# Interleaved destination rows and two issuing queues for the placing DMAs of an attention and expert layer

## The diff under test

Before, the eight dimensions of one copy `k` stood in eight neighbouring rows of `stk`; now dimension `d` of copy `k` stands in row `64 c + 6 d + k`. The contraction sums over the same rows in another order. For chunks 0 and 1, SP issues the 12 placing DMAs of the keys and ScalarE, after the second parts of chunk 1, the 12 of the queries. GpSimd issues the first two loads of `xs` when its scatter has landed, instead of SP. Chunks 2 and 3 are placed by GpSimd as before, in the new rows.

```diff
             for k, which in enumerate((Q_PARTS, K_PARTS)[q]):
                 if which == n + 1:
                     for c in range(2):
-                        r = 64 * c + k * HD
-                        engine.dma_start(stk[r:r + HD, q, :, half * 2 * CT:(half + 1) * 2 * CT],
+                        engine.dma_start(stk[64 * c + k:64 * c + ROWS:PARTS, q, :, half * 2 * CT:(half + 1) * 2 * CT],
                                          part[q][n][64 * c:64 * (c + 1), :]).then_inc(placed[half][q], 16)
...
-            for q in (1, 0):
-                for n, ready in enumerate((first_part, second_part, third_part)):
-                    place_part(sp, q, 0, n, ready)
-            sp.wait_ge(s_scat, 16 * TILES)
-            load_slots(0)
-            load_slots(1)
+            for n, ready in enumerate((first_part, second_part, third_part)):
+                place_part(sp, 1, 0, n, ready)
...
+            pool.wait_ge(s_scat, 16 * TILES)
+            for i in range(2):
+                pool.dma_start(xs[i][:, :, :], slot_rows(xs_dram, i, 2)).then_inc(xs_first[i], 16)
...
                 second_parts(0, chunk)
+                if chunk == 1:
+                    for n, ready in enumerate((first_part, second_part, third_part)):
+                        place_part(act, 0, 0, n, ready)
...
             def rows_T(t):
-                if t % 2 == 0:
-                    pe.wait_ge(xs_loaded[t // 2 % 2], 16 * (t // 4 + 1))
+                if t % 2 == 0 and t < 4:
+                    pe.wait_ge(xs_first[t // 2], 16)
+                elif t % 2 == 0:
+                    pe.wait_ge(xs_loaded[t // 2 % 2], 16 * (t // 4))
```

More of the change, by code:

```diff
@@ L203, in layer_program @@
         xs_loaded = [sem(f"xs_loaded{i}") for i in range(2)]
+        xs_first = [sem(f"xs_first{i}") for i in range(2)]
         xsT_done = sem("xsT_done")
@@ L275, in place_part, with slot_rows @@
                     for c in range(2):
-                        r = 64 * c + k * HD
-                        engine.dma_start(stk[r:r + HD, q, :, half * 2 * CT:(half + 1) * 2 * CT],
+                        engine.dma_start(stk[64 * c + k:64 * c + ROWS:PARTS, q, :, half * 2 * CT:(half + 1) * 2 * CT],
                                          part[q][n][64 * c:64 * (c + 1), :]).then_inc(placed[half][q], 16)
+        def slot_rows(ap, i, k):
+            return ap[2 * i * P:(2 * i + k) * P, :].rearrange("(k p) d -> p k d", p=P)
         block = ctx.enter_context(nc.Block())
@@ L308, in store_y @@
                 sp.dma_start(slot_rows(ys_dram, i, k), y_sb[i % 2][:, 0:k, :]).then_inc(y_stored[i % 2], 16)
-            def slot_rows(ap, i, k):
-                return ap[2 * i * P:(2 * i + k) * P, :].rearrange("(k p) d -> p k d", p=P)
             def load_w1(t):
```

## The computation

```python
# attention: 16 heads of 8 dimensions, keys and values through a latent of 32
q = rope(heads(xn @ W_q)); k = rope(heads(layernorm(xn @ W_dkv) @ W_uk))
scores = einsum('bhqd,bhkd->bhqk', q, k) / sqrt(8)         # causal
out = softmax(scores) @ v @ W_o
# experts: each row goes to the best of 8
idx = argmax(xn @ Wr + br); gate = softmax(xn @ Wr + br)[idx]
y = gate * (gelu(xn @ W1[idx] + b1[idx]) @ W2[idx] + b2[idx])
```

## The kernel as it stood

| what | value |
|---|---|
| median of 3 runs | 328.48 us (327.29 to 330.12) |
| the profiled execution | 330.04 us, span 328.3 us |
| busy, share of the span | PE 60%, DVE 41%, ACT 35%, POOL 32% |
| chain that ended last | DMA 30%, PE 29%, SP's queue 11%, DVE 10%, ACT 8%, POOL 7% |
| its largest lines | `xs<-xs_dram` 17%, `stk<-part` 9%, issuing in line 277 6% |
| placing DMAs | 24 from SP, 24 from POOL, 128.0 KB each |

### Its profile

How to read it: one execution, slowest core, us unless ns; L and a number is a source line. 1 busy time by engine, 2 the same in 40 slices (tenths; PEclk the granted TensorE clock), 3 DMA queues, 4 the chain that set the end, 5 groups by cost and what they waited for, 6 DMA issues and landing times.

```text
span 328.3 us, 4969 instructions
## 1 busy us (share of the span) xinstructions
PE 197.3 (60%) x1744; PEld 127.0 (39%) x1744; DVE 133.8 (41%) x312; ACT 113.4 (35%) x227; POOL 105.2 (32%) x189
## 2 busy tenths in 40 slices
PE   0893986200007151602867677888997889889672
PEld 0752432000007151602766565653443444444342
DVE  4838676000005202000002232347766767778124
ACT  2322430001005222300443333245772736646740
POOL 4010776000000409300000000006765577676860
PEclk9999995555555858775789989899997999999997
DMA  7960626555550849998344433200010111111111
GB/s 213 283 179 4 187 81 92 78 70 70 63 64 0 131 79 138 132 109 136 86 141 112 114 112 113 67 25 13 21 30 13 35 41 36 30 42 42 52 44 34
DMA packets 25872, 27.21 MB, mean 83 GB/s; under 512 B 5044, under 2 KB 18484, under 8 KB 25844
## 3 DMA queue, kind: packets, MB, share of 16 engines
q1 hardware_dynamic: 21848, 21.11, 29.7%
q0 software_dynamic: 2944, 5.25, 10.2%
q10 hardware_dynamic: 1056, 0.52, 0.6%
HBM read 15.11 MB, written 5.23 MB: 62 GB/s over the span
## 4 chain that ended last, share of the span: by engine, by line
DMA 30%; PE 29%; SPq 11%; DVE 10%; ACT 8%; POOL 7%; issue 5%; DVEq 0%; POOLq 0%; ACTq 0%
DMA xs<-xs_dram 17%; DMA stk<-part 9%; SPq L277 6%; PE bank L1070 6%; POOL probs_all L454 5%; PE wide L1060 5%; PE bank L1028 3%; ACT probs_all L608 3%; PE bank L936 3%; PE bank L878 2%; DMA rot<-inv_dram 2%; ACT xnT L559 2%; POOL xn L446 2%; PE bank L947 1%; PE bank L1037 1%
## 5 line engine op out<-in xcount | busy, mean ns | idle before, releaser
L454 POOL TENSOR_SCALAR_AFFINE_SELECT probs_all<-probs_all 128x512 f32<-128x512 f32 x64 | 40.9, 663 | 114.9 <-ACT probs_all L608 114.3
L1052 PE MATMUL wide<-ident,xs 128*128 128x128 f32 x23 | 8.5, 371 | 87.3 <-DMA xs<-xs_dram 85.9
L608 ACT ACTIVATE probs_all<-wide 128x1536 f32<-128x1536 f32 x32 | 46.4, 1450 | 38.6 <-PE wide L968 38.2
L765 DVE TENSOR_REDUCE mx<-bank 128x2 f32<-128x512 f32 x64 | 41.1, 683 | 15.9 <-PE bank L947 15.8
L785 DVE TENSOR_TENSOR y_sb<-bank,w 128x128 f32<-128x128 f32 x23 | 6.7, 291 | 95.1 <-PE bank L1070 95.1
L1052 PEld LDWEIGHTS wide<-ident,xs 128*128 128x128 f32 x23 | 4.0, 173 | 91.1 <-DMA xs<-xs_dram 48.2
L277 POOL DMA_DIRECT2D stk<-part x24 | 13.5, 569 | 64.5 <-ACT part L517 51.5
L559 ACT ACTIVATE xnT<-wide,w 128x128 f32<-128x128 f32 x92 | 26.2, 368 | 20.8 <-PE wide L1060 20.8
L1070 PE MATMUL bank<-w,xnT 128*128 x184 | 30.9, 321 | 3.7 <-ACT xnT L559 3.0
L1028 PE MATMUL bank<-probs_all,v_all_pads 128*32 128x128 f32 (+1 forms) x512 | 28.1, 337 | 6.1 <-POOL probs_all L454 5.7
L1060 PE MATMUL wide<-xsT,w 128*128 128x128 f32 x184 | 31.1, 325 | 0.0
(11 more groups left out here) (130 smaller groups left out, 289.9 us busy)
## 6 DMA issues: line engine op xcount, KB each, us to landing
w<-in_W1b SPq DMA_DIRECT2D x23, 322.0 KB, 3.0
stk<-part SPq DMA_DIRECT2D x24, 128.0 KB
stk<-part POOLq DMA_DIRECT2D x24, 128.0 KB, 11.4
xs<-xs_dram SPq DMA_DIRECT2D x11, 128.0 KB, 3.2
ys_dram<-y_sb SPq DMA_DIRECT2D x11, 128.0 KB, 1.9
xs_dram<-probs_all SPq DMA_DIRECT2D x5, 256.0 KB, 7.1
out_rows<-o_sb SPq DMA_DIRECT2D x8, 128.0 KB, 1.9
rot<-inv_dram SPq DMA_DIRECT2D x28, 32.0 KB
```

Source lines behind the costliest of these rows:

```text
L454: pool.affine_select(out=rows, in_=rows, compare_op=ALU.is_ge, fill=0.0, base=0, pattern=[[0, G], [1, P]], channel_multiplier=-1).then_inc ...
L608: nc.scalar.activation(probs[s % 2], p_st[:, :], ACT.Exp, scale=float(HD) ** -0.5).then_inc(exp_done, 1)
L765: v.tensor_reduce(mx[:, pp, 1, c, uu, :], bk.rearrange("p (a n) -> p a n", n=S), AX.X, ALU.max).then_inc(sm_read, 1)
```

## Measured

The edit saved 13.1% of the run time.

The changed kernel takes 287.54 us (median of 4 runs, 284.13 to 289.79) against 328.06 us before; the ratio is 0.8687, 95% interval 0.8596 to 0.8779, so 13% less time. The ratio compares the faster runs alone (284.13 and 286.43 us of the changed kernel), as its two others lie over 1.5% above its fastest.

A forecast was written before the change was run, and what follows sets the result against it. The prediction took slow placing transfers, each writing eight neighbouring rows, to bound 50 to 160 us. From 328.5 us it took 23 us (first placing) and 16 us (second): about 289 us, 270 to 317 us in 8 of 10 cases.

The forecast's parts named there:

- What bounds the stretch: From 50 to 160 us the kernel waits for transfers, slow in themselves because each writes eight neighbouring rows; 30.22 us wait before chunk 2.
- 67 GB/s would be 122 GB/s at a full share: While chunks 0 and 1 are placed, DMA engines 0.55 busy move 67 GB/s, reckoned as 122 GB/s if fully busy.
- The first placing: Placing of chunks 0 and 1: 24 transfers, 3.15 MB, 47 us at 67 GB/s; faster transfers save some 23 us before 98.58 us.
- Twice as fast: The 24 placing transfers of chunks 0 and 1 were taken to run at about double their 67 GB/s.
- The second placing: Placing of chunks 2 and 3 under the expert stage: three row loads have 27 us of excess, 16 us taken back.
- The sum: Whole kernel: 328.5 - 23 - 16 is about 289 us, with the attention behind only shifted.
- The two issuing queues: Placing of chunks 0 and 1 issued from two queues: little saved by itself; ScalarE's issuing costs some microseconds inside its wait.
- The way to the other side: Strongest rival: the rate belongs to the engines used, both queues share 67 GB/s, about 332 us; no separate chance given.
- The page that the prediction named: Trainium skill page, cited for the placing transfers: four neighbouring partitions share a port, said to fit the low rate of 67 GB/s.

## Afterwards

### Why the prediction was right, and where a step of it was not

The prediction was 289 us (270 to 317); 287.54 us were measured.

- **What bounds the stretch.** The prediction read the wait for the placing DMAs as the bound, and the transfers as slow in themselves, since the DMA engines were half busy at 67 GB/s; it put this down to the eight neighbouring rows that each transfer writes. This held. The main cause of the 41 us is that the eight rows of a transfer no longer stand side by side: with the interleaved rows alone and all queues as before the kernel took 285.56 us (ratio 0.8615, interval 0.8561 to 0.8668), and its placing moved 153 GB/s from 60 to 70 us where that of the kernel before moved 65. How the rows bring this about was not measured. The prediction's reckoning that 67 GB/s would be 122 GB/s at a full share did not describe it: the placing of the changed kernel moved 150 GB/s at 46.8% of the engines' time, against 48.0% before, so what changed was the time of a packet and not the share.
- **The first placing, 23 us expected.** It gave 26.6 us (ScalarE's next step at 71.96 us instead of 98.58 us). "Twice as fast" was a little low: 150 GB/s against 65 for the placing from 60 to 70 us is 2.3 times.
- **The second placing, 16 us expected.** The waits of the three row loads beside it fell from 35.7 to 15.6 us, which is 20.1 us. With the second placing alone put back into neighbouring rows they waited 29.6 us and the kernel took 300.97 us.
- **The sum.** Both terms came out larger, 46.7 us in the profiled pair against the 39 us expected. The medians of the two kernels lie only 40.5 us apart, so that 289 us lies within 2 us of the measured median is in part luck.
- **The two issuing queues, expected to save little by themselves.** This step failed as it was put. With the queues changed and the rows side by side the kernel took 319.36 us against 332.0 us, a ratio of 0.9642 (0.9555 to 0.9729), so 3.6% less time. Only on top of the interleaved rows do they show no gain: the placing ended at 71.96 us with both changes and at 71.10 us with the rows alone, since the placing moves 150 GB/s with both and 153 GB/s with the rows alone from 60 to 70 us. The gains of the two changes do not add, which fits that both lift the same limit.
- **The way to the other side.** The prediction put 332 us on the case that the rate belongs to the DMA engines, so that two queues share 67 GB/s. The case did not come, and its premise is refuted: two queues into neighbouring rows moved 93 GB/s of the placing from 60 to 70 us, where one queue had moved 65, and one queue into interleaved rows moved 153.
- **The page that the prediction named.** The Trainium skill (SBUF — State Buffer, "Door 1: The DMA port swizzle") has four neighbouring partitions on one port and some 27 GB/s as the limit of a port. By that, an estimate, eight neighbouring rows, two ports, would take 54 GB/s, and eight rows two apart, four ports, 109 GB/s. Measured for the placing alone were 64 to 65 GB/s for the first (0.65 MB from 60 to 70 us, 0.58 MB from 79 to 88 us) and 148 GB/s for the second. The direction agrees, the numbers do not; the transfers of both halves of the heads follow each other in a queue, and how many of them were in flight at a time was not measured.

### What to carry to other kernels

When a transfer between tensors on the chip is slow, read the GB/s beside the share of busy DMA engines: here half busy at 65 GB/s meant slow packets and not idle room, and a change of the rows that they write gave 150 GB/s at the same share. Split the GB/s by queue first, as a window holds other transfers too. Where the order of rows is free, as the rows of a contraction are, let each transfer write rows that stand apart; here it added no instruction, and with the rows alone the kernel took 285.56 us against 332.0 us. Price two cures of one limit together, since each may have a gain alone and the second none on top of the first.

### What the runs showed of the hardware

Two issuing queues moved more than one, though their transfers kept the DMA engines no busier: 93 GB/s against 65 for the placing from 60 to 70 us, at 46.4% and 48.0% of the engines' time, with every transfer writing eight neighbouring rows. The Trainium skill (DMA: Bandwidth & Descriptors, "Issuing engines are not separate DMA queues") says that issuing on several engines saves only the sequencer's time. With the rows apart the trace agrees (153 GB/s with one queue, 150 with two); with the rows side by side it does not, and the measurement decides.

Placing rows two apart was as fast as six apart in the first placing (148 and 150 GB/s); two apart had been expected to fall between six apart and side by side.

Placing into neighbouring rows also slowed other transfers beside it. From 90 to 107 us, with the second placing put back into neighbouring rows, the loads and stores in SP's queue moved 1.06 MB at 46.7% of the engines' time; with interleaved rows they moved 1.73 MB at 37.6%. A weight load of 322 KB took 9.9 us to land against 6.0 us (medians).
